# Two more edge halves among each layer's projections, in a graph transformer kernel

## The edit

One condition of the table. In the projections of layers 1 to 3 the halves now come behind the twelve odd tiles and behind tile 24, 13 in place of 11; in layer 0, where they start at tile 8, 9 in place of 8. The barrier ("k", 2), the attention ("c", 3) and the feed-forward tiles ("f", 25) keep their entries. Since there are 160 halves in all and the table hands them out in order, the last ones move forward: the entries before the change added up to 161, so that the last feed-forward tile had none; now they add up to 168, and the last eight feed-forward tiles of layer 3 have none.

```diff
     for L in range(LAYERS):
         for i in range(NT):
-            take(("a", L, i), int(i in (1, 4, 6, 8, 11, 13, 15, 18, 20, 22, 24) and (L > 0 or i >= 8)))
+            take(("a", L, i), int((i % 2 == 1 or i == NT - 1) and (L > 0 or i >= 8)))
         for x in range(len(CHUNKS)):
             take(("k", L, x), int(x in (2, 6)))
         for i in range(AHEAD):
```

## The computation

```python
logits = einsum('ehd,ehd->eh', q[dst], k[src]) / sqrt(32)          # 50000 edges, 8 heads
expv = exp(logits - segment_max(logits, dst)[dst])
agg = segment_sum((expv / denom[dst])[:, :, None] * v[src], dst)   # graph branch
...
for i in range(4):                                                 # dense branch
    h = layernorm(x) * ln1_g[i] + ln1_b[i]
    q = softmax(h @ Wq[i], -1); k = softmax(h @ Wk[i], -2); v = h @ Wv[i]
    x = x + (q @ (k.T @ v per head)) @ Wo[i] + bo[i]
    x = x + gelu((layernorm(x) * ln2_g[i] + ln2_b[i]) @ W1[i] + b1[i]) @ W2[i] + b2[i]
```

## Where the time went without the edit

| | |
|---|---|
| median of 3 runs | 1952.7 us (1943.89 to 1953.19) |
| profiled execution | 1951.33 us, span 1949.5 us |
| PE / DVE / ACT / POOL busy | 1577.7 / 1371.2 / 907.4 / 1180.0 us |
| query gathers, 400 | 534.7 us on POOL, 1337 ns each |
| key and value gathers, 400 | 531.5 us on POOL, 1329 ns each |
| values times weights, 80 | 122.3 us on DVE, 1529 ns each |
| running sums, 320 (of five in a half, four) | 158.8 us on DVE, 496 ns each |

### Its profile

How to read it: one execution, slowest core, us unless ns; L and a number is a source line. 1 busy time by engine, 2 the same in 40 slices (tenths; PEclk the granted TensorE clock), 3 DMA queues, 4 the chain that set the end, 5 groups by cost and what they waited for, 6 DMA issues and landing times. The chain is left out here.

```text
span 1949.5 us, 25929 instructions
## 1 busy us (share of the span) xinstructions
PE 1577.7 (81%) x8793; PEld 1280.0 (66%) x8793; DVE 1371.2 (70%) x3124; ACT 907.4 (47%) x2416; POOL 1180.0 (61%) x884
## 2 busy tenths in 40 slices
PE   2898756999976699988756999976649996429998
PEld 1344446999744599984446999744549995219997
DVE  6876877667788866767876667788826655889513
ACT  0115424667543366655424667543336663024443
POOL 0426775778888578787675778887637873721100
PEclk9898978999988899998987999988879997769999
DMA  6576564656765655567564656765975594100002
GB/s 134 166 215 184 145 151 112 160 157 162 191 163 145 159 144 160 162 179 170 132 159 111 161 152 162 195 157 145 202 142 149 158 215 121 42 15 1 1 1 67
DMA packets 216026, 270.31 MB, mean 139 GB/s; under 512 B 119704, under 2 KB 164832, under 8 KB 215895
## 3 DMA queue, kind: packets, MB, share of 16 engines
q0 software_dynamic: 148128, 164.73, 34.6%
q1 hardware_dynamic: 67767, 103.93, 19.6%
HBM read 193.74 MB, written 73.90 MB: 137 GB/s over the span
## 5 line engine op out<-in xcount | busy, mean ns | idle before, releaser
L490 POOL DMA_INDIRECT QWB<-q_tab,dst_i x400 | 534.7, 1337 | 201.6 <-issue 110.0
L497 POOL DMA_INDIRECT KV<-kv_tab,src_i x400 | 531.5, 1329 | 189.6 <-issue 117.0
L1277 PE MATMUL bank<-hT,w_big 128*128 128x125 f32 x4000 | 472.7, 277 | 0.0
L1277 PEld LDWEIGHTS bank<-hT,w_big 128*128 128x128 f32 x4000 | 462.7, 194 | 0.3
L1286 PE MATMUL bank<-w_down,hg 128*125 128x256 f32 x2000 | 454.3, 380 | 0.0
L1286 PEld LDWEIGHTS bank<-w_down,hg 128*125 128x125 f32 x2000 | 367.4, 188 | 50.9
L1119 ACT ACTIVATE hg<-bank,b_mix 128x125 f32<-128x125 f32 x800 | 226.3, 372 | 72.1 <-PE bank L1277 71.5
L1324 PE MATMUL bank<-w_qkv,hT 128*125 128x512 f32 x400 | 205.9, 640 | 0.0
L1261 PEld LDWEIGHTS bank<-ident,xh 125*128 125x128 f32 x500 | 71.1, 147 | 160.9 <-issue 141.0
L1319 PE MATMUL bank<-w_qkv,hT 128*125 128x256 f32 x400 | 117.0, 418 | 68.8 <-DVE qe L796 41.3
L1108 ACT ACTIVATE hT<-bank,ln 128x125 f32<-128x125 f32 x200 | 90.0, 450 | 166.8 <-PE bank L1261 161.6
(11 more groups left out here) (216 smaller groups left out, 2121.5 us busy)
## 6 DMA issues: line engine op xcount, KB each, us to landing
log<-S SPq DMA_DIRECT2D x80, 595.0 KB
QWB<-q_tab,dst_i POOLq DMA_INDIRECT x400
KV<-kv_tab,src_i POOLq DMA_INDIRECT x400, 5.8
log<-S SPq DMA_DIRECT2D x80, 69.1 KB
w_big<-in_L_mix_W SPq DMA_DIRECT2D x4, 1024.0 KB, 9.8
w_down<-in_L_mix_W SPq DMA_DIRECT2D x4, 1024.0 KB, 17.7
kv_tab<-kvs SPq DMA_DIRECT2D x5, 577.5 KB
xm<-in_x SPq DMA_DIRECT2D x5, 560.0 KB
```

The source lines that it names most:

```text
L490: gp.indirect_dma_start(out=Q[:, b % 2, t, :], out_offset=None, in_=q_tab, in_offset=bass.IndirectOffsetOnAxis(ap=dst_i[:, b * T + t:b * T ...
L497: gp.indirect_dma_start(out=KV[:, b % 2, t, :], out_offset=None, in_=kv_tab, in_offset=bass.IndirectOffsetOnAxis(ap=src_i[:, b * T + t:b * ...
L1277: ins = mm(psH(i, half)[:, k, :], w_big[:, c, (4 * half + k) * 128:(4 * half + k + 1) * 128], columns_in[:, c, :], start=(c == 0), stop=(c ...
```

## Measured

Change in run time: +0.39%.

The changed kernel takes 1963.16 us (median of 18 runs, 1955.47 to 1969.84) against 1953.62 us (18 runs, 1943.89 to 1963.63): a ratio of 1.0039, with an interval from 1.0021 to 1.0056. The profiled execution took 1964.26 us, with a span of 1962.0 us, 12.5 us over the 1949.5 us of before.

What follows compares the result with a forecast made beforehand. It took VectorE and GpSimd, both without room, to bound the projections and TensorE the feed-forward; about +25 us in the projections less about 9 at the end gave +16, 1968 us, range 1948 to 1984.

Steps and rivals of the forecast that it cites:

- the projections: Projections, layers 0 to 3: seven added halves cost near 29 us, about +25 after attention's slack.
- 9 us saved at the end: End of kernel: the last half finishes earlier, so the 8.89 us boundary-row read-back is hidden and about 9 us come back.
- slack in the attention: Attention: its slack gives back a few us of the near 29 us added in the projections.
- the prediction's other side: Projections: new halves fill VectorE's waits, 14.8 us a layer, adding some 2; about 1950 us total; no separate chance given.
- 4.4 us for a sums half: Projections: VectorE time for one sums half, about 4.4 us from 1529 and 496 ns; two halves some 8.3 us a layer.
- Layer 0's one extra half: Layer 0's projections: one added half was to cost 3 to 4 us.
- a second bound on the projections: Projections: GpSimd needs 16.4 us for a batch's ten gathers, 8.2 a half, so it has no room either.
- where the prediction had put TensorE alone: Feed-forward tiles: TensorE bounds them, 198 of 199 us busy, so halves cost little and removing eight returns little.

## Afterwards

### Why the prediction held in its range, and which steps failed

**The outcome.** The forecast was 1968 us, 1948 to 1984, with 0.65 on slower by over 0.5%. The kernel takes 1963.16 us, slower by 0.39% (0.21 to 0.56): inside the range, on the side that was forecast, and short of the size that was called likeliest; that class had 0.25. Of its two terms one, the projections, had the right size in the sum, though not in its parts, and the other, 9 us saved at the end, did not come; a third, 16.1 us in layer 3's feed-forward, was not in the sum. That the total came within 5 us is luck, since the two misses have opposite signs.

**The main cause: VectorE's work and its order in the projections.** The prediction said that seven more halves add some 29 us there, less a few from slack in the attention, since neither VectorE nor GpSimd has room. The projections took 421.5 us over the four layers in place of 399.2, +22.4. In layer 3 VectorE was busy 93.4 us where it had been busy 84.8. With the two extra halves put in layer 3 alone, VectorE was busy 7.7 us longer in its projections and they grew by 6.9, from 100.0 to 106.9 us, where 8 to 9 had been put; VectorE's waits for the copied keys fell from 7.1 to 4.1 us there, so that they took up a part, as the prediction's other side had it, but a small one. (The prediction's 4.4 us for a sums half is more than the two figures it names give, 1.53 and five times 0.50, or 4.0 us; the trace has 4.5 us for it, from 1266.04 to 1270.55, with one more product in it.) Layer 0's one extra half cost nothing: its projections stayed at 94.4 us, while its waits for the copied keys went from 17.0 to 12.4 us. That term had been put at 3 to 4 us. Attention gave nothing back: it took 120.9 us in all, in place of 118.9.

**The part that GpSimd had in this argument was wrong in two layers of three.** The prediction read 16.4 us for ten gathers as a second bound on the projections. With three query gathers in place of five, GpSimd's work in layer 3's projections fell from 89.3 to 70.0 us, and they took 109.0 us in place of 111.7; in layer 1 108.3 in place of 109.2. Layer 2 lost more, 4.9 us. GpSimd was busy nearly without a gap, but it works two batches ahead, and in the projections of the changed kernel VectorE waited for gathered keys and values 4.0 us in layer 2 and not at all in layers 1 and 3. Where the two halves were added in layer 3 alone that wait was 5.7 us, so in such a layer the gathers do take a part. Where they also cost was where the prediction had put TensorE alone: VectorE waited for them 8.6 to 12.4 us in the last tiles of each of the first three feed-forwards, and with fewer of them these waits were gone and the feed-forwards fell from 206 to between 200 and 202 us a layer. That was one run, and it does not part the gathers' issue from their traffic.

**The term that was missing: -16.1 us in layer 3's feed-forward.** In the kernel before, the reload of 6.4 MB ahead of the last layer's attention held the running sums' stores back, ScalarE stood 28.7 us for one of them, and that feed-forward took 229.0 us where the others take 205. The trace of the kernel before has this stage as slow (TensorE busy 173.7 us of the 200 from 1405 on, where layer 2's feed-forward has 198 of 199), and the prediction did not ask why. The changed table hands layer 3 its halves shifted by an odd number, so that even and odd ones change places. The store held back lands some 70 us after the reload's start with either table (68.5 and 70.6 us), but the first even half that needs it comes 56.6 us after that start and not 40.5: one feed-forward tile later, behind an attention that is 9 us longer. So the wait is 13.6 us. That the shift does it, and not the added halves nor the tiles left free at the end, is shown twice: with one half taken out of layer 2 and none added, the wait was 13.3 us and the feed-forward 217.6; with two halves added in layer 3 and no shift ahead of it, it was 32.4 us and 233.3. The shift alone was no gain for the kernel (1955.62 us, level with before), since attention and the end took 8.6 and 6.4 us more there. With the reload sent in five pieces between the stores the wait went, layer 3's feed-forward took 200 to 202 us with either table, and the changed table cost 24.8 us (1949.34 against 1924.5). That is what the changed table costs with the hold gone, its added halves and their order together; the 9.5 us of the medians is this with a shorter hold set against it, which is luck.

**The term that did not come: 9 us at the end.** The prediction took the read-back of the boundary rows, 8.89 us on the chain of waits, as saved once the edge work ends earlier. The rows did arrive early, but from the feed-forward's end to the kernel's end it took 313.5 us and before 314.7. The wait had hidden another: GpSimd's additions (two of 2.9 us) start with the feed-forward's end too, and beside them six one-hot comparisons of VectorE took 6.88 us in place of 1.74. With the additions held back until the boundary was ready, the comparisons took 1.74 us and the kernel 1951.45 us, which is level with the kernel before. The keys are then copied 3.3 us behind the feed-forward's end and not 8.4, so some 5 of the 9 us were had by a second edit; the other 7 of its 12 us have other sources, and how much of them the kernel before would gain by the same edit was not tried. The Trainium skill, SBUF, in the section "SBUF: two separate sides", has VectorE and GpSimd share one pair of ports under an exclusive lock, held for a whole instruction, where VectorE runs in a mode that uses both its ports or has two inputs in SBUF. Whether the comparisons run in such a mode no trace here shows; the stretched comparisons beside the additions agree with such a block (6.88 against 1.74 us).

**A second effect of the order.** An even half needs a step of ScalarE, which stands in ScalarE's program ahead of the dense tiles' work. Attention takes about 34 us where it has two even halves and one odd, and 25 to 27 where it has two odd and one even, in both kernels; the shift swaps the layers, and so the sum hardly moves. An even half behind the last feed-forward tile makes ScalarE wait 10.6 us for the logits ahead of the next projections. Before, this fell on layer 2 (105.8 us against 98.6 and 100.0); after, on layers 1 and 3 (109.2 and 111.7 against 106.2). With one half taken out behind layer 2's last tile of the kernel before, layer 3 still began with an odd half and took 99.6 us. So of the 22.4 us in the projections a few belong to this order and not to the count of halves: 5.8 to 7.2 us is what such a place costs in the kernel before, and there is one more of them after. A part of the wait is GpSimd's: with fewer gathers it was 5.2 us. That split is argued from the stages; no run changed this place alone in the changed table.

### What to carry to other kernels

A table that hands out work in order does two things when one entry changes: it moves load, and it shifts every later item, so that a different kind meets each fixed event. Look first for the events that cost most for one kind (here a bulk load ahead of small stores on the same queue), and take them away before comparing placements: sending the load in pieces brought 29 us at once, and only then did the comparison show that the placement cost 25 us and not 10. And when a wait on the chain is to be removed, look at what starts at the same moment, as it may take the wait's place.

### What was not expected of the hardware

- Small stores issued on SP behind two reloads of 3.1 MB kept ScalarE waiting 28.7 us; with the reloads in five pieces no such wait is above 5 us. The Trainium skill, DMA: Bandwidth & Descriptors, in the section "Queues, rings and completion order", says that each DMA engine takes the descriptors of a ring in order, which agrees with stores held behind a reload.
- One-hot comparisons of VectorE on 125x125 take 0.28 us alone (1.74 us for six) and up to 2.9 us each beside an addition of GpSimd on 125x1280.
- GpSimd issuing gathers nearly without a pause (89.3 us busy of 111.7, and 0.3 us of issue behind each of 64) did not pace layer 3's projections: 19 us less of its work shortened them by 2.7 us. In layer 2, where VectorE had waited 4.0 us for what it gathers, they were shortened by 4.9 us.
